# Attention values and their denominators in one tile of 32 columns, divided with the queries on the partitions

## The diff under test

The values of two heads (2a and 2a+1) and two columns of ones share a 32-column tile, so that one matmul yields values and denominators: 16 matmuls a turn instead of 32. ScalarE copies the result to `both`. When a tile of 128 queries is complete, TensorE transposes it twice so that queries lie on the partitions; VectorE divides there (a reciprocal of 16 columns, one product); TensorE transposes back, and ScalarE copies to `attn` for the projection. The projection of a tile and what follows for unit 0 come one turn later, and the matching steps for unit 1 one expert later.

```diff
-VW = C + HS
+VP = HEADS // 2
+VW = 32 * VP + HS
+DEN = 2 * HS
 # GpSimd
+            for r in range(2):
+                at_ = 32 * VP * r + DEN + r
+                pool.memset(vals[:, :, :, at_:at_ + 32 * (VP - 1) + 1:32], 1.0).then_inc(vals_zeroed, 1)
-                if i == 12:
+                if i == 13:
                     inverse_deviation(0, 0, mv_ready, UT, var_done, rstd_ready)
-                if n == 3:
+                if n == 4:
                     inverse_deviation(1, 0, mv_ready, UT, var_done, rstd_ready)
 # TensorE
-                for col in range(2):
-                    for j in range(GRP):
+                for half in range(2):
+                    for r in range(2):
                         for g in range(GRP):
-                            rows = slice(32 * g, 32 * g + 32)
-                            lhs = ones_head[:, j, :] if col else vals[:, s, c % VRING, C * j + 32 * g:C * j + 32 * g + 32]
-                            last = mm(bank_o[rows, QB * col:QB * (col + 1)], lhs, probs[:, i % 2, GRP * g + j, :],
-                                      start=col == 0 and j == 0, stop=j == GRP - 1)
+                            a = GRP * half + g
+                            at_ = 32 * VP * r + 32 * a
+                            last = mm(bank_o[32 * g:32 * g + 32, QB * half:QB * (half + 1)], vals[:, s, c % VRING, at_:at_ + 32],
+                                      probs[:, i % 2, 2 * a + r, :], start=half == 0 and r == 0, stop=r == 1)
+            def turn_both(s, t):
+                pe.wait_ge(both_ready, SEQS * (2 * t + 1) + s + 1)
+                for half in range(2):
+                    last = pe.transpose(bank_o[:, P * (half + 1):P * (half + 2)], both[:, s, half, :], ident)
+                last.then_inc(both_turned, 1)
+            def turn_attn(s, t):
+                n = nth_tile(s, t)
+                pe.wait_ge(attn_q_ready, n)
+                if n < LAST_TILE:
+                    use_bank_m(attn_ready, n)
+                pe.transpose(turned_attn(s, t), attn_q[:].rearrange("p a r d -> p (a r d)"), ident).then_inc(attn_turned, 1)
                 if 1 <= i and k1 + 2 <= NCAND:
                     turn(s1, k1 + 2)
+                if closes(i - 3):
+                    turn_both(*tile_of(i - 3))
 ...
-                if i >= 4 and turn_of(i - 4)[1] % 2 == 1:
-                    project_out(turn_of(i - 4)[0], turn_of(i - 4)[1] // 2)
+                if closes(i - 5):
+                    project_out(*tile_of(i - 5))
 ...
                 if i == TURNS:
                     up(0)
-                if i == 13:
+                if i == 14:
                     turn_x1(0)
-                if i == 15:
+                if i == 16:
                     turn_gates(0)
+                if closes(i - 3):
+                    turn_attn(*tile_of(i - 3))
                 if i >= 2:
                     values(i - 2)
-                if i == 13:
+                if i == 14:
                     gate_logits(0)
+            up(1)
+            turn_both(1, TILES - 1)
             project_out(0, TILES - 1)
-            project_out(1, TILES - 1)
-            up(1)
             for n in range(N_UP):
                 if 2 <= n + 1 < N_UP:
                     up(n + 1)
+                if n == 0:
+                    turn_attn(1, TILES - 1)
+                if n == 1:
+                    project_out(1, TILES - 1)
                 down(n)
-                if n == 1:
+                if n == 2:
                     turn_x1(1)
-                if n == 2:
+                if n == 3:
                     gate_logits(1)
-                if n == 4:
+                if n == 5:
                     turn_gates(1)
 # ScalarE
+            def copy_both(i):
+                s, k = turn_of(i)
+                act.wait_ge(o_done, i + 1)
+                if k >= 2 and k % 2 == 0:
+                    act.wait_ge(both_turned, nth_tile(s, k // 2 - 1))
+                act.activation(both[:, s, :, QB * (k % 2):QB * (k % 2 + 1)], bank_o[:, 0:P].rearrange("p (h q) -> p h q", h=2),
+                               ACT.Copy).then_inc(both_ready, 1)
+            def copy_attn(s, t):
+                n = nth_tile(s, t)
+                act.wait_ge(attn_turned, n)
+                wait(act, y_done, n - SEQS)
+                act.activation(attn[:, s, :], turned_attn(s, t), ACT.Copy).then_inc(attn_ready, 1)
 # VectorE
-            def normalise(i):
-                s, k = turn_of(i)
-                dve.wait_ge(o_done, i + 1)
-                dve.reciprocal(rden[:], bank_o[:, QB:2 * QB]).then_inc(rden_done, 1)
-                dve.wait_ge(rden_done, i + 1)
-                if k >= 2 and k % 2 == 0:
-                    dve.wait_ge(y_done, nth_tile(s, k // 2 - 1))
-                dve.tensor_tensor(attn[:, s, k % 2, :], bank_o[:, 0:QB], rden[:], ALU.mult).then_inc(attn_ready, 1)
+            def normalise(s, t):
+                n = nth_tile(s, t)
+                turned = bank_o[:, P:3 * P].rearrange("p (a m) -> p a m", a=VP)
+                dve.wait_ge(both_turned, n)
+                dve.reciprocal(rden[:], turned[:, :, DEN:DEN + 2]).then_inc(rden_done, 1)
+                dve.wait_ge(rden_done, n)
+                wait(dve, attn_turned, n - 1)
+                dve.tensor_tensor(attn_q[:], turned[:, :, 0:DEN].rearrange("p a (r d) -> p a r d", r=2),
+                                  rden[:].unsqueeze(3).to_broadcast([P, VP, 2, HS]), ALU.mult).then_inc(attn_q_ready, 1)
-                if i == 12:
+                if i == 13:
                     shift1(0)
-                if i == 14:
+                if i == 15:
                     gates_shift(0)
 ...
-                if i == 14:
+                if i == 15:
                     gates_rank(0)
                     gates_weigh(0)
-                if i == 15:
+                if i == 16:
                     lower_x(0)
             lower_x(1)
-            normalise(TURNS - 1)
-            residual(0, TILES - 1)
-            residual(1, TILES - 1)
             for n in range(N_UP):
-                if n == 1:
+                if n == 2:
                     shift1(1)
                 hidden(n)
                 if n == 0:
+                    normalise(1, TILES - 1)
+                    residual(0, TILES - 1)
                     tile_moments(0, TILES - 1)
+                if n == 1:
+                    residual(1, TILES - 1)
                     tile_moments(1, TILES - 1)
```

More of the change, by code:

```diff
@@ L120, in post_ln_layer @@
         too_many = sb("too_many", [P, 1])
-        ones_head = sb("ones_head", [P, GRP, 32])
         wq_in_sb = sb("wq_in_sb", [P, C])
@@ L146, in post_ln_layer @@
         kvs = sb("kvs", [P, SEQS, 2, KVS])
-        vals = sb("vals", [P, SEQS, VRING, GRP * VW])
+        vals = sb("vals", [P, SEQS, VRING, 2 * VW])
         kt_hi = sb("kt_hi", [P, SEQS, KRING, P], F32R)
@@ L160, in post_ln_layer @@
         probs = sb("probs", [P, 2, HEADS, QB])
-        rden = sb("rden", [P, QB])
-        attn = sb("attn", [P, SEQS, 2, QB])
+        both = sb("both", [P, SEQS, 2, P])
+        rden = sb("rden", [P, VP, 2])
+        attn_q = sb("attn_q", [P, VP, 2, HS])
+        attn = sb("attn", [P, SEQS, P])
         z1 = sb("z1", [P, UNITS, UT, C])
@@ L238, in post_ln_layer @@
         wo_in = sem("wo_in")
-        tables_ready, ones_zeroed = sem("tables_ready"), sem("ones_zeroed")
+        tables_ready = sem("tables_ready")
         qbf_ready, qhi_ready, q_lo_done = sem("qbf_ready"), sem("qhi_ready"), sem("q_lo_done")
@@ L244, in post_ln_layer @@
         perm_ready, mask_ready, max_ready = sem("perm_ready"), sem("mask_ready"), sem("max_ready")
-        rden_done, attn_ready, z1_ready = sem("rden_done"), sem("attn_ready"), sem("z1_ready")
+        rden_done, attn_q_ready, z1_ready = sem("rden_done"), sem("attn_q_ready"), sem("z1_ready")
+        both_ready, attn_ready, both_turned, attn_turned = sem("both_ready"), sem("attn_ready"), sem("both_turned"), sem("attn_turned")
         stats_done, mv_ready, x1_ready, shift_ready = sem("stats_done"), sem("mv_ready"), sem("x1_ready"), sem("shift_ready")
@@ L306, in place, with closes, tile_of, turned_attn @@
             return t // half, half * s + t % half
-        def y_bank(s, t):
-            return bank_o if (s, t) == (SEQS - 1, TILES - 1) else bank_m
+        LAST_TILE = SEQS * TILES
+        def closes(i):
+            return i >= 0 and turn_of(i)[1] % 2 == 1
+        def tile_of(i):
+            s, k = turn_of(i)
+            return s, k // 2
+        def turned_attn(s, t):
+            return bank_o[:, 3 * P:4 * P] if nth_tile(s, t) == LAST_TILE else bank_m[:, 0:P]
         def mask_of(s, k):
@@ L381, in _ @@
             pool.wait_ge(vals_zeroed, 1)
+            for r in range(2):
+                at_ = 32 * VP * r + DEN + r
+                pool.memset(vals[:, :, :, at_:at_ + 32 * (VP - 1) + 1:32], 1.0).then_inc(vals_zeroed, 1)
+            pool.wait_ge(vals_zeroed, 3)
             def spread_lo(s):
@@ L412, in spread_values @@
```

(85 more changed lines are left out.)

## The computation

```python
def attn(x, ...):                       # x: 16 x 512 x 128, 16 heads of 8
    top_k_idx = top_k(causal(x @ Wks + bks), 64)
    probs = softmax(einsum('bhtd,bhtkd->bhtk', q, k[top_k_idx]) / sqrt(8))
    out = einsum('bhtk,bhtkd->bhtd', probs, v[top_k_idx])
    return out.reshape(B, T, C) @ Wo.T + bo
x = layernorm(x + attn(x, ...))
# feed-forward: 8 experts of 128x128x128, the 2 best by gate, and one shared expert
x = layernorm(x + ffn(x, ...))
```

## The kernel as it stood

| what | value |
|---|---|
| time, median of 3 runs | 162.21 us (162.2 to 162.36) |
| profiled execution, span of the slowest core | 160.6 us (cores 152.6 to 160.6) |
| TensorE busy | 123.4 us, 77% |
| VectorE busy | 105.1 us, 65% |
| GpSimd busy | 90.0 us, 56% |
| ScalarE busy | 66.5 us, 41% |
| TensorE busy from 50 to 70 us | 20.0 us |
| from one turn's values to the next, mean from 45.02 to 73.64 us | 4.1 us |
| from one expert's up to the next, 114.34 to 116.62 us | 2.3 us |
| mean granted clock, 100 to 110 us | 0.66 |

### Its profile

One profiled execution on the slowest core, in us unless ns is written; L12 is line 12 of the kernel. 1 busy time (PEld: TensorE's weight loads), 2 busy tenths in 40 slices (PEclk: granted clock), 3 DMA queues, 4 the chain that ended last, 5 costly groups with the idle time before them and its releaser, 6 DMA issues.

```text
span 160.6 us, 4795 instructions; the slowest of 8 cores (152.6 to 160.6 us)
## 1 busy us (share of the span) xinstructions
PE 123.4 (77%) x1950; PEld 91.1 (57%) x1950; DVE 105.1 (65%) x264; ACT 66.5 (41%) x142; POOL 90.0 (56%) x105
## 2 busy tenths in 40 slices
PE   0806657856999999999799685398998958899910
PEld 0302214534776777777577563386976846787810
DVE  7116645646587998799957961667766459599342
ACT  2501042433344455555654420719946244463200
POOL 8903144489998667998985233366660083861020
PEclk9999999999999999999999999559999999999985
DMA  5865304792000000000000018700002990002002
GB/s 122 115 164 128 75 6 93 151 260 77 4 4 6 6 4 0 4 4 6 4 4 0 7 45 242 240 1 4 0 0 29 162 336 5 2 2 65 0 0 65
DMA packets 11239, 9.81 MB, mean 61 GB/s; under 512 B 5569, under 2 KB 8386, under 8 KB 11218
## 3 DMA queue, kind: packets, MB, share of 16 engines
q1 hardware_dynamic: 10640, 9.25, 23.1%
q10 hardware_dynamic: 578, 0.26, 1.1%
HBM read 7.97 MB, written 0.56 MB: 53 GB/s over the span
## 4 chain that ended last, share of the span: by engine, by line
PE 35%; DVE 21%; issue 15%; POOL 12%; ACT 8%; DMA 7%; ACTq 1%; POOLq 1%; DVEq 0%
PE bank_b L490 10%; PE bank_kv L490 9%; PE bank_o L490 7%; DMA bias_all<-in_b_kvs 7%; DVE q_hl L1042 4%; DVE probs L1048 3%; POOL xe L440 3%; POOL maxmask L404 3%; PE bank_m L490 2%; PE bank_a L490 2%; ACT x L797 2%; DVE rowmax L953 2%; DVE xn_sb L1003 2%; PE bank_kv L523 2%; ACT q_hl L830 2%
## 5 line engine op out<-in xcount | busy, mean ns | idle before, releaser
L404 POOL TENSOR_TENSOR maxmask<-rowmax,mask 128x512 bf16<-128x512 f32 x32 | 32.6, 1038 | 12.3 <-PE bank_b L490 5.9
L440 POOL TENSOR_TENSOR xe<-xt_sb,gate_b 128x512 f32<-128x512 f32 x16 | 20.3, 1281 | 18.8 <-DMA gate_b<-gate_dram 13.5
L790 ACT ACTIVATE probs<-bank_b 128x512 f32<-128x512 f32 x32 | 17.6, 594 | 15.7 <-PE bank_b L490 15.7
L953 DVE TENSOR_REDUCE rowmax<-bank_a 128x4 f32<-128x512 f32 x32 | 20.5, 682 | 5.4 <-PE bank_a L490 5.4
L490 PEld LDWEIGHTS bank_kv<-w_sb,probs 128*128 128x128 f32 x144 | 19.3, 199 | 4.2 <-DVE probs L1048 2.8
L490 PE MATMUL bank_kv<-w_sb,probs 128*128 128x128 f32 x144 | 20.2, 286 | 1.3 <-DVE probs L1048 1.3
L1042 DVE TENSOR_TENSOR q_hl<-xe,q_hl 128x512 fp32r<-128x512 f32 x15 | 14.2, 945 | 8.1 <-ACT q_hl L830 8.0
L490 PE MATMUL bank_b<-qbd_hl,kt_hi 32*128 32x256 f32 x128 | 16.7, 338 | 0.6 <-PE bank_b L490 0.3
L830 ACT ACTIVATE q_hl<-xe 128x512 fp32r<-128x512 f32 x16 | 10.0, 627 | 15.3 <-POOL xe L440 14.5
L490 PE MATMUL bank_kv<-wkvs_sb,xt_sb 128*64 128x257 f32 (+1 forms) x28 | 10.5, 463 | 4.9 <-DMA xt_sb<-in_x_t 4.9
L490 PE MATMUL bank_a<-mask,minus_same_bf 32*128 32x512 bf16 x64 | 13.3, 411 | 0.6 <-ACT kt_bf L781 0.6
(11 more groups left out here) (131 smaller groups left out, 283.0 us busy)
## 6 DMA issues: line engine op xcount, KB each, us to landing
gate_b<-gate_dram SPq DMA_DIRECT2D x16, 256.0 KB, 7.2
gate_b<-in_w SPq DMA_DIRECT2D x2, 576.0 KB, 7.0
qbd_hl<-q_hl SPq DMA_DIRECT2D x8, 96.0 KB, 2.1
w_sb<-in_w SPq DMA_DIRECT2D x1, 576.0 KB, 9.2
xt_sb<-in_x_t SPq DMA_DIRECT2D x2, 256.0 KB, 6.6
xn_sb<-in_x SPq DMA_DIRECT2D x2, 256.0 KB, 11.0
out_y<-xn_sb SPq DMA_DIRECT2D x4, 128.0 KB, 1.9
table<-in_consts SPq DMA_DIRECT2D x1, 482.0 KB, 9.6
```

Of the source, the lines that this page charges most:

```text
L404: pool.tensor_tensor(maxmask[:, i % 2, g], rowmax[:, i % 2, g].unsqueeze(2).to_broadcast([P, PAIRS, P]), mask_of(s, k).unsqueeze(1).to_bro ...
L440: pool.tensor_tensor(x_of(n), x1t[:, u, :], gate_b[u][:, ORDER[e], :], ALU.mult).then_inc(xe_ready, 1)
L790: act.activation(probs[:, i % 2, PER_BANK * g:PER_BANK * (g + 1)].rearrange("p h q -> p (h q)"), bank_b[g][:], ACT.Exp, scale=SCALE).then_ ...
L953: dve.tensor_reduce(rowmax[:, i % 2, g], bank_a[g][:].rearrange("p (a j) -> p a j", a=PAIRS), AX_X, ALU.max).then_inc(max_ready, 1)
```

## Forecast, written ahead of the run

TensorE was taken to pace the sixteen attention turns, with the units' gate chains through memory behind it. After a 3 us gain, 5 us lost were halved to 2.3 us slower: 164.5 us, range 159 to 168 us.

## Measured

New time over old: 1.114, so slower.

The changed kernel takes 180.36 us (median of 4 runs, 179.06 to 180.82) against 162.2 us for the kernel before: a ratio of 1.114 with a 95% interval of 1.106 to 1.122. It is 18.2 us slower. Some executions of a kernel run in a slower state, and the times of the kernels here are medians of the others, two to four runs of each changed kernel.

What follows compares the result with a forecast made beforehand.

Steps and rivals of the forecast that it cites:

- The gain, 3 us by the end of the turns: Attention turns: dropping the ones_head matmuls saves about 6 us, less 2.4 us for six tiles' transposes and some copies; net 3 us.
- The strongest way to the other side: Each turn saves its full half microsecond, VectorE being relieved too; turns make up unit 0's later gates; 159.5 us; faster: 0.30.
- Unit 0's gates, 5 us later by program order and 2 us after the gain: Unit 0's normalisation moves one turn later, its gates turned behind up(0) on TensorE; first scaled expert input follows the gate transfer.
- a little waiting: Attention turns: copies on ScalarE and a little waiting for them take some more of the gain; no separate size given.
- The last tile, about 1 us: Before down(0), the last tile must be turned, divided, turned back and copied: about 1 us more.
- unit 1's chain, 2.3 us: Unit 1's chain moves one expert, 2.3 us; TensorE already stalled for its gates, so a later arrival moves the end.
- Parts will overlap or be absorbed, so I take half: After the turns: of 5 us lost after the gain, only half was counted, giving 2.3 us slower.

## Looking back

### Why the prediction had the direction right and the size wrong

Forecast were 2.3 us slower, in a range of 159 to 168 us; measured are 18.2 us slower, 180.36 us. The main cause is the one that it named, a later way of the gates, but it is far larger: the new steps were queued so that the chain through the gates (a unit's normalisation, its gates, their transfer, the first scaled input) came late twice. With the new values tile kept, and only the chain and the last tile put back to earlier places in the queues, the kernel took 163.35 us; so 17.0 of the 18.2 us go away with the order alone and 1.2 us remain. Even these are not the tile alone, as the last tile then stood in the way of the second expert's projection (5.9 us from the start of the first scaled input to it, against 4.2 us before, means of the cores).

**The gain, 3 us by the end of the turns: too large.** The 0.47 us a turn saved were sized rightly, but a tile's transposes cost 0.63 us instead of 0.4 us, so six tiles 3.8 us instead of 2.4 us, and waits for the copy come on top. Over eight middle turns a turn became 0.11 us shorter, where 3 us in thirteen turns would be 0.23 us. The strongest way to the other side, a full half microsecond saved in each turn, failed on the same numbers.

**Unit 0's gates, 5 us later by program order and 2 us after the gain: the step that failed most.** They left 11.3 us later (mean of the cores, 89.4 to 100.7 us). The order on TensorE, where the gates are turned behind the first expert's projection, was seen; exchanging the two recovered 3.5 us. What was passed over as "a little waiting" for the copies on ScalarE is the other part: the copy that the transposes need stood in the queue behind the normalisation of unit 0, which itself waited for VectorE, and TensorE stood still for 3.05 us. With that copy queued first the kernel took 174.3 us, 6.0 us less. With unit 0's whole chain at its old turns it took 168.64 us, 11.7 us less.

The Trainium skill, "TensorE: Matmul & The Clock Gate", section "Architectural detail: the array is 16× 32×32, not 1× 128×128", calls the queues of ScalarE and VectorE "strict FIFO". The trace agrees: the copy's input was complete before 81 us, and it ran at 83.31 us, after the normalisation.

**No term for the clock.** Each long hole in TensorE's work was followed by work at a lowered clock, 0.65 on the mean from 86 to 90 us and 0.50, that is 1.2 instead of 2.4 GHz, from 96 to 102 us. The first expert's projection then took 2.7 us instead of 1.5 us, on the very path of the gates. The same page of the Trainium skill, section "What's actually happening", says that "the default state is throttled, and activity releases the throttle"; the holes of 3.05, 2.81 and 8.43 us and the rows behind them fit that. With the copy to `both` queued first, the wait of 3.05 us fell to 0.59 us and the granted clock on that core was 1.00 from 82 to 90 us. What the clock alone costs was not isolated.

**The last tile, about 1 us, and unit 1's chain, 2.3 us: together too small.** From unit 0's gates to unit 1's gates it took 28.1 us before and 34.1 us after, 6.0 us more where 3.3 us were counted. The last tile's copy and division were queued behind the first scaled expert input, which waits for the gate transfer, so they began only when TensorE had already stood still for 8.43 us. Put ahead of it, with unit 1's steps at the old experts, they gave back 5.3 us.

**"Parts will overlap or be absorbed, so I take half": wrong.** Delays on one chain added up: 11.3 us to unit 0's gates and 6.0 us from there to unit 1's gates make 17.3 us, and the time grew by 18.2 us. In all six kernels measured against the one before, the lateness of unit 1's gates (2.4 to 17.3 us, mean of the cores) and the time lost (1.2 to 18.2 us) lie within 1.5 us of each other, so next to nothing is absorbed behind the gates. Before, TensorE stalled for unit 1's gates on three of the eight cores (1.5 to 1.8 us), after on all eight (0.8 to 4.8 us). The halving was argued from no row, and its sum is off: 2, 1 and 2.3 us make 5.3 us, half of which is 2.65 us and not 2.3 us. But even undivided they give only 167.5 us, so the terms were too small before they were halved.

That the timetable matters without the new tile was tested the other way round: the kernel before, with only its chain moved one turn and one expert later, took 171.38 us, 8.7 us more. The rest of the loss comes only with the timetable and the new tile together. How much each hand-over costs in that company was not separated further.

### What to carry to other kernels

A step that hands work from one engine to the next must be placed in each engine's queue by who waits for it, not by where the code reads well: a 0.25 us copy behind a normalisation and a gate transpose behind a projection cost 6.0 and 3.5 us. Before moving a chain "one turn later" for room, find whether it ends in a transfer that later work waits for; here its whole shift was paid, and nothing of it should be discounted without a row that shows slack. And count an added hand-over per tile against the saving per turn: here 0.47 us saved became 0.1 us.

### What the runs showed that was not expected

The clock fell after TensorE had taken up its work again: it was 1.00 from 80 to 84 us, with 0.95 us of work in it, and 0.65 from 86 to 90 us, where TensorE was busy all the time. So here a short hole was paid for later, in rows that look fully busy.

The cores of one execution differ more than one change is worth: 152.6 to 160.6 us before, 167.9 to 178.7 us after, and the slowest is not the same core. The mean over all cores of one milestone, when unit 1's gates leave, ordered all seven kernels as their times did (117.5 us to 134.8 us), where single cores would have misled: core 1 lost 7.3 us and core 3 lost 25.1 us (153.6 to 178.7 us).
